# Inverse norms by one cubic step and one Newton round, their bound applied where they are multiplied in

### What does this kernel compute?

```python
def l2norm(t):
    return t / jnp.maximum(jnp.linalg.norm(t, axis=-1, keepdims=True), 1e-12)
...
qkv = x @ Wqkv
q, k, v = jnp.split(qkv, 3, -1)            # 16 heads of 64 channels
q = l2norm(q) * qs
k = l2norm(k) * ksc
q = q * cos * scale + rotate_half(q) * sin * scale
k = k * cos * inv + rotate_half(k) * sin * inv
out = local_attention(q, k, v)             # window of 32, softmax
return out.reshape(b, n, INNER) @ Wo
```

### Which lines change?

The three Newton rounds become one cubic step (y = r (1.875 - 1.25 u + 0.375 u^2) with u = r^2 s) and one Newton round. The maximum of the sums with 1e-24 ahead of them is gone; in its place the spread inverse norms are held at no more than 1e12 where they are multiplied in, by scalar_tensor_tensor instructions with min and mult, of which each takes one half (128 x 512) of the queries or keys. A tile `rn_kept` of 128 x 128 in SBUF is added.

```diff
--- before.py
+++ after.py
@@ -104,7 +104,7 @@
 
 
 RSQRT_MAGIC = float(0x5F3759DF)
-RSQRT_STEPS = 3
+NORM_MOST = 1.0e12
 
 SETUP = [
     "dta_re", "dta_im", "turns", "text_mask", "context_mask", "wave_j_whole", "cos_turns", "cos_whole", "cos_frac", "sin_turns", "sin_whole", "sin_frac",
@@ -355,6 +355,7 @@
 
         xsT = sb("xsT", [D, T])
         rnT = sb("rnT", [128, T])
+        kept = sb("rn_kept", [128, T])
         nm = sb("nm", [T, NH])
         psums = sb("psums", [T, NH])
         rsum = sb("rsum", [T, NH])
@@ -1684,36 +1685,44 @@
                 dve.wait_ge(done["ss"], n + 1)
                 dve.wait_ge(done["kr"], n)
                 dve.wait_ge(done["qr"], n)
-                sums, step = bank["ss"], bank["ss_step"]
-                dve.tensor_scalar(sums, sums, 1e-24, None, ALU.max).then_inc(dve_own.sem, dve_own.step("done"))
+                sums, step, r = bank["ss"], bank["ss_step"], rnT[:]
+                dve.tensor_scalar(r.bitcast(I32), sums.bitcast(I32), -0.5, RSQRT_MAGIC, ALU.mult, ALU.add).then_inc(dve_own.sem, dve_own.step("done"))
                 dve.wait_ge(dve_own.sem, dve_own.turn)
-                dve.tensor_scalar(rnT[:].bitcast(I32), sums.bitcast(I32), -0.5, RSQRT_MAGIC, ALU.mult, ALU.add).then_inc(dve_own.sem, dve_own.step("done"))
-                for i in range(RSQRT_STEPS):
-                    dve.wait_ge(dve_own.sem, dve_own.turn)
-                    dve.tensor_tensor(step, rnT[:], sums, ALU.mult).then_inc(dve_own.sem, dve_own.step("done"))
-                    dve.wait_ge(dve_own.sem, dve_own.turn)
-                    dve.scalar_tensor_tensor(step, step, -0.5, rnT[:], ALU.mult, ALU.mult).then_inc(dve_own.sem, dve_own.step("done"))
-                    dve.wait_ge(dve_own.sem, dve_own.turn)
-                    ins = dve.scalar_tensor_tensor(rnT[:], step, 1.5, rnT[:], ALU.add, ALU.mult)
-                    if i < RSQRT_STEPS - 1:
-                        ins.then_inc(dve_own.sem, dve_own.step("done"))
-                ins.then_inc(done["newt"], 1)
+                dve.tensor_tensor(step, r, sums, ALU.mult).then_inc(dve_own.sem, dve_own.step("done"))
+                dve.wait_ge(dve_own.sem, dve_own.turn)
+                dve.tensor_tensor(kept[:], step, r, ALU.mult).then_inc(dve_own.sem, dve_own.step("done"))
+                dve.wait_ge(dve_own.sem, dve_own.turn)
+                dve.tensor_scalar(step, kept[:], 0.375, -1.25, ALU.mult, ALU.add).then_inc(dve_own.sem, dve_own.step("done"))
+                dve.wait_ge(dve_own.sem, dve_own.turn)
+                dve.tensor_tensor(step, step, kept[:], ALU.mult).then_inc(dve_own.sem, dve_own.step("done"))
+                dve.wait_ge(dve_own.sem, dve_own.turn)
+                dve.scalar_tensor_tensor(r, step, 1.875, r, ALU.add, ALU.mult).then_inc(dve_own.sem, dve_own.step("done"))
+                dve.wait_ge(dve_own.sem, dve_own.turn)
+                dve.tensor_tensor(step, r, sums, ALU.mult).then_inc(dve_own.sem, dve_own.step("done"))
+                dve.wait_ge(dve_own.sem, dve_own.turn)
+                dve.scalar_tensor_tensor(step, step, -0.5, r, ALU.mult, ALU.mult).then_inc(dve_own.sem, dve_own.step("done"))
+                dve.wait_ge(dve_own.sem, dve_own.turn)
+                dve.scalar_tensor_tensor(r, step, 1.5, r, ALU.add, ALU.mult).then_inc(done["newt"], 1)
 
             def queries_normed(n):
 
                 dve.wait_ge(done["kr"], n + 1)
                 dve.wait_ge(done["qaddA"], n + 1)
                 dve.wait_ge(done["qaddB"], n + 1)
-                q = turns_of[n % 2][:, 1:3, :].rearrange("p k (c t) -> p k c t", t=T)
-                dve.tensor_tensor(q, q, spread(n, "qr").unsqueeze(1).to_broadcast([128, 2, 4, T]), ALU.mult).then_inc(done["qn"], 1)
+                for i in range(1, 3):
+                    q = chunks(turns_of[n % 2][:, i, :])
+                    ins = dve.scalar_tensor_tensor(q, spread(n, "qr"), NORM_MOST, q, ALU.min, ALU.mult)
+                ins.then_inc(done["qn"], 1)
 
             def keys_normed(n):
 
                 dve.wait_ge(done["kr"], n + 1)
                 dve.wait_ge(done["kaddA"], n + 1)
                 dve.wait_ge(done["kaddB"], n + 1)
-                k = turns_of[n % 2][:, 5:7, :].rearrange("p k (c t) -> p k c t", t=T)
-                dve.tensor_tensor(k, k, spread(n, "kr").unsqueeze(1).to_broadcast([128, 2, 4, T]), ALU.mult).then_inc(done["kn"], 1)
+                for i in range(5, 7):
+                    k = chunks(turns_of[n % 2][:, i, :])
+                    ins = dve.scalar_tensor_tensor(k, spread(n, "kr"), NORM_MOST, k, ALU.min, ALU.mult)
+                ins.then_inc(done["kn"], 1)
 
             def normed(n):
```

### What does the profiler show before the change?

How to read it: one execution, slowest core, us unless ns; L and a number is a source line. 1 busy time by engine, 2 the same in 40 slices (tenths; PEclk the granted TensorE clock), 3 DMA queues, 4 the chain that set the end, 5 groups by cost and what they waited for, 6 DMA issues and landing times.

```text
span 453.7 us, 10685 instructions; the slowest of 8 cores (447.5 to 453.7 us)
## 1 busy us (share of the span) xinstructions
PE 359.8 (79%) x3900; PEld 290.1 (64%) x3912; DVE 289.0 (64%) x751; ACT 257.0 (57%) x806; POOL 177.2 (39%) x187
## 2 busy tenths in 40 slices
PE   0041895789878586989898989898989898989887
PEld 0020745679677465867676768685858686868686
DVE  0777759354454845767676767575757575757562
ACT  4942212156663414576766767675858494949462
POOL 0009101624330141638472727272725353444400
PEclk9999998599989959999999999999999999999999
DMA  3999000000000600000060006000600060000000
GB/s 81 296 304 342 3 0 1 1 1 2 1 1 7 233 0 2 1 2 1 1 239 2 1 1 241 1 1 1 239 2 1 1 237 3 2 2 1 1 8 7
DMA packets 4327, 25.82 MB, mean 57 GB/s; under 512 B 971, under 2 KB 2228, under 8 KB 3252
## 3 DMA queue, kind: packets, MB, share of 16 engines
q1 hardware_dynamic: 4276, 25.14, 16.4%
HBM read 25.01 MB, written 0.13 MB: 55 GB/s over the span
## 4 chain that ended last, share of the span: by engine, by line
PE 30%; issue 23%; DVE 22%; ACT 18%; POOL 4%; DMA 1%; POOLq 0%; DVEq 0%; SPq 0%; ACTq 0%
ACT arena L1365 11%; PE pAB L1031 5%; PE pC L1084 5%; DVE arena L1680 4%; ACT arena L1358 3%; DVE pC L1695 2%; DVE pC L1693 2%; PE pD L1007 2%; PE pAB L925 2%; PE pAB L1025 2%; DVE rnT L1697 2%; DVE nm L1749 2%; PE pAB L1109 2%; PE pC L823 2%; PE pC L1077 2%
## 5 line engine op out<-in xcount | busy, mean ns | idle before, releaser
L656 POOL TENSOR_TENSOR arena<-arena,rsum 128x512 f32<-128x512 f32 x44 | 45.8, 1042 | 104.7 <-DVE rsum L1765 104.7
L1365 ACT ACTIVATE arena<-pAB,nm 128x128 f32<-128x128 f32 x192 | 68.6, 395 | 19.1 <-DVE nm L1749 19.1
L650 POOL TENSOR_TENSOR arena<-arena 128x512 f32<-128x512 f32 x48 | 60.1, 1273 | 18.4 <-DVE arena L1680 18.4
L1749 DVE TENSOR_REDUCE nm<-pAB 128x4 f32<-128x512 f32 x48 | 31.6, 683 | 37.8 <-PE pAB L1031 37.8
L1365 ACT ACTIVATION_READ_ACCUMULATOR arena<-pAB,nm 128x1 f32 x192 | 45.0, 234 | 0.0
L1327 ACT COPY arena<-pC 128x512 f32<-128x512 f32 x24 | 13.9, 578 | 52.0 <-PE pC L1084 52.0
L1680 DVE TENSOR_TENSOR arena<-pC,tables 128x1024 f32<-128x1024 f32 x26 | 30.7, 1220 | 6.1 <-ACT arena L1358 6.1
L763 PE MATMUL pAB<-ident_sb,XD 128*128 128x128 f32 x2 | 0.9, 447 | 38.2 <-DVE XD L176 28.8
L1077 PE MATMUL pC<-xsT,WL 128*128 128x128 f32 x208 | 26.6, 283 | 2.6 <-ACT xsT L1350 2.6
L1680 DVE TENSOR_TENSOR arena<-pD,tables 128x1024 f32<-128x1024 f32 x22 | 25.9, 1220 | 4.0 <-issue 3.4
L1120 PE MATMUL pAB<-ident_sb,arena 128*128 128x128 f32 x192 | 27.6, 276 | 0.5 <-POOL arena L656 0.3
(11 more groups left out here) (329 smaller groups left out, 897.0 us busy)
## 6 DMA issues: line engine op xcount, KB each, us to landing
WL<-w_l SPq DMA_DIRECT2D x6, 2624.0 KB, 11.5
arena<-mw SPq DMA_DIRECT2D x1, 2048.0 KB, 17.3
WL<-mw SPq DMA_DIRECT2D x1, 2048.0 KB, 22.3
W<-w SPq DMA_DIRECT2D x1, 972.0 KB
R<-r SPq DMA_DIRECT2D x1, 840.0 KB, 7.5
W<-w SPq DMA_DIRECT2D x1, 568.0 KB, 9.6
rope_sb<-rope SPq DMA_DIRECT2D x1, 384.0 KB
B<-l_b SPq DMA_DIRECT2D x1, 384.0 KB
```

Of the source, the lines that this page charges most:

```text
L650: pool.tensor_tensor(r[:, 4 * x + 1 + half, :], r[:, 4 * x + 1 + half, :], r[:, 4 * x + 3 * (1 - half), :], ALU.add).then_inc(done[f"{name ...
L656: pool.tensor_tensor(prob[:, in_group(g), :], prob[:, in_group(g), :], rsum[:, in_group(g)].unsqueeze(2).to_broadcast([T, 4, T]), ALU.mult ...
L1365: ins = act.activation(prob[:, h, :], group(g)[:, 128 * (h % 4):128 * (h % 4) + 128], ACT.Exp, bias=nm[:, h:h + 1], accum_out=psums[:, h:h ...
L1749: dve.tensor_reduce(nm[:, in_group(g)], chunks(group(g)), AX.X, ALU.max, negate=True).then_inc(done[f"neg{g}"], 1)
```

### What were the times without the change?

| | |
|---|---|
| median of 3 runs | 453.58 us (453.5 to 487.6) |
| the profiled execution | 455.45 us |
| its span, slowest core (core 0) | 453.7 us |
| spans of the other cores | 447.5 to 452.4 us |
| TensorE's mean granted clock, core 0 | 0.966 of full speed |
| busy: TensorE, VectorE, ScalarE, GpSimd | 79%, 64%, 57%, 39% |

### What was expected?

Two nearly equal paths, VectorE's multiplications and inversion and ScalarE/TensorE's transposes, outputs and projections, were taken to bound each round. Eleven rounds (-0.1) and the start (-0.37) gave about -0.5 us: 453.1 us, range 450.3 to 456.6.

### Faster or slower?

Run time stayed within half a per cent, down by 0.36%.

| | before | changed |
|---|---|---|
| median of 20 runs | 453.78 us | 452.28 us |
| ratio of the times | | 0.9964 (95% interval 0.9954 to 0.9975) |
| the profiled execution | 455.45 us | 452.85 us |
| its span, slowest core | 453.7 us (core 0) | 451.1 us (core 3) |

The change makes the kernel faster by 1.6 us (1.1 to 2.1). Predicted were 0.5 us. A second measurement gave 0.9948 (0.9932 to 0.9965), 2.4 us (1.6 to 3.1).

What follows compares the result with a forecast made beforehand.

Steps and rivals of the forecast that it cites:

- The inversion leads, but the projection is as late; 0.15 us of 0.66 reach `attended`.: Ahead of `attended`: TensorE's projection caps the gain of the 0.66 us shorter inversion at 0.15 us a round.
- Rival A: At `attended`: the projection does not hold it back, all 0.66 us count, 447.5 us; chance 0.1.
- D: In the inversion: instructions from and to SBUF are longer, so nothing is saved there, 455.3 us; chance 0.03.
- Instructions 0.33 us apart, nine of them; tensor_scalar on SBUF unknown.: In the inversion: 9 dependent instructions in place of 11, 0.66 us less; one tensor_scalar reading `rn_kept` had no row.
- A half lets its follower start after 0.61 us and ends after 0.69; +0.08 each.: In the queries' and keys' normalisings: two overlapping halves cost +0.08 us ahead of `normed` and +0.08 ahead of the scores.
- Rival B: In the normalisings: the halves do not overlap, +0.30 us a round, 456.9 us; chance 0.12.
- The keys release the scores.: Ahead of TensorE's scores: the keys' normalising is the last wait met, 0.18 us before, so its +0.08 us counts.
- rival C: Ahead of the scores: gate matmuls and TensorE's issue release them, hiding the keys' +0.08 us, 452.2 us; chance 0.18.
- Sum of a round -0.01 us.: One loop round: -0.15 + 0.08 - 0.02 + 0.08 = -0.01 us; over eleven rounds -0.1 us.
- such a hitch: In single rounds: a changed instruction stream may move or repeat a 0.32 us delay, some 0.3 us each way.
- The first inversion gives -0.53 + 0.16.: In the start: `values(0, 1)` comes 0.53 us earlier, the two normalisings cost 0.16, together -0.37 us.
- Total 0.5 us.: Whole kernel: -0.1 us from eleven rounds and -0.37 from the start, about -0.5 us, 453.1 us.

Runs made afterwards that it cites:

- one more: Changed kernel with one dependent instruction more in the inversion (the maximum with 1e-24 put back), 10 in all; ratio to the kernel before 0.9981.
- three more: Changed kernel with three dependent instructions more in the inversion (a second Newton round), 12 in all; ratio to the kernel before 1.0110.
- keys in the idle time: Changed kernel with the maximum back, queries' normalising whole, keys' in two tensor_tensor, the first between `normed` and `normed_out`; ratio to the kernel before 0.9852.
- the inversion alone: Changed kernel with each normalising again one tensor_tensor of 128x1024 and no bound on the inverse norms; ratio to the kernel before 0.9944.
- the halves alone: Kernel before with its 11-instruction inversion, only the normalisings cut in halves with the bound; ratio to the kernel before 1.0022.

### Why was the prediction right, and which steps missed?

- *The inversion leads, but the projection is as late; 0.15 us of 0.66 reach `attended`.* Right, to 0.01 us: the gap went from 0.19 to 0.04, "one more" is free, "three more" costs 0.47, and a later projection is paid in full. Rival A (447.5 us) is out, and so is D (455.3), as the inversion did get shorter.
- *Instructions 0.33 us apart, nine of them; tensor_scalar on SBUF unknown.* Right: the first inversion takes 2.92 us in place of 3.58, two steps of 0.33 less. The tensor_scalar that reads `rn_kept` takes 295 ns.
- *A half lets its follower start after 0.61 us and ends after 0.69; +0.08 each.* The direction and rate are right. Measured are +0.06 ahead of `normed`, 686 ns for a half, and together +0.12 us at the band (0.14 in the prediction's sum, 0.12 by the 5.55 us among its signs). Rival B does not hold: two halves of 0.69 us take 1.29 us together. The prediction set the Trainium skill ("VectorE: DVE Perf Modes", section "The DRAIN you can't avoid") against the overlap, but took only half of it: the section states that the next instruction does not start until the pipeline is empty, and then that one that is not held starts earlier. These halves, with no wait between them, follow the second part: 0.60 us apart at a length of 0.69. The advice of the Trainium skill to keep the number of instructions small ("VectorE: DVE Perf Modes", section "Rules for kernel authors") is borne out all the same: the second instruction costs some 0.06 us.
- *The keys release the scores.* Right, and shown only by "keys in the idle time": the load follows them by 0.17 to 0.18 us in the rows of every kernel shown, in that one even ahead of the gate matmuls' end. The measured time does not tell this: 452.28 us is nearer to rival C's 452.2 than to the forecast's 453.1, and rival C is wrong. It came that close by the start and the clock, which neither of them had right.
- *Sum of a round -0.01 us.* Measured -0.04, from 23.07 to 23.03: -0.15 at the gap and +0.11 behind it. Over the eleven distances -0.1 was predicted and -0.53 measured: ten times -0.04, -0.30 for the one late round of the earlier trace rows, which did not come back, +0.11 for the last distance (the first `attended` of its pair comes earlier by the gap, the second does not), and +0.06 for one round that is 0.06 longer than the rest. The prediction had put such a hitch at 0.3 us "each way".
- *The first inversion gives -0.53 + 0.16.* This term was mis-sized. Measured from the first inversion's start to the first scores: -0.54, made of -0.67 and +0.13. The cap of 0.53, "when TensorE is free", was the idle time shown in the earlier trace rows. It was read on one core, at the lower clock, and from the modelled end of the transposes: there the next matmul starts before that end, and at the full clock the wait was longer (1.13 us on core 6). So the whole 0.67 us came through.
- *Total 0.5 us.* Measured are 1.6. The traces account for 1.1 us; for the rest the prediction had no term, and it is likely, not shown, that it comes from the clock in the start. The change is three times as large as forecast, and the forecast of the time holds because all its terms are small beside the 453 us. The chances (0.95 for no more than 2%) and the range held.

### What carries over to other kernels?

A chain of waits shows one releaser. Before a shortened step is booked as a gain, look for the other wait of the instruction behind it and when it was met; here that cut 0.66 us to 0.15. Then look where an engine waits anyway and move work into that time: the same arithmetic in VectorE's two idle stretches, ahead of `attended` and ahead of `normed_out`, was worth 6.7 us, where the change itself gave 1.6 to 2.4. And an end of a matmul in the profile is no floor for what follows it: twice here a cap that I had read from one was too tight. Last, read an idle time that is to cap a gain on more than the slowest core: here it was 0.53 us on one and 1.13 on another.

### What did the runs show of the hardware?

- VectorE has short hitches that come with the program, and not with the data or the core. In "the inversion alone" the distance from the second to the third `attended` is 23.26 to 23.29 us on all eight cores, where 22.92 is usual; VectorE starts the second pair of multiplications 0.35 us later than in the round after it. The late round and the one behind it, core 0:

```profile
228.36 0.17 DVE L1770 RECIPROCAL rsum<-psums 128x4 f32<-128x4 f32 x1
229.30 2.36 DVE L1681 TENSOR_TENSOR arena<-pD,tables 128x1024 f32<-128x1024 f32 x2 [0.77 <-issue]
```

```profile
251.64 0.17 DVE L1770 RECIPROCAL rsum<-psums 128x4 f32<-128x4 f32 x1
252.22 2.36 DVE L1681 TENSOR_TENSOR arena<-pD,tables 128x1024 f32<-128x1024 f32 x2 [0.42 <-issue]
```

  The kernel before has one of 0.3 us in another place, "three more" one of 0.27 us in its tenth distance, each on all cores in the same round; the changed kernel and "the halves alone" have none of that size. TensorE has them too: in single rounds of single cores the scores start 0.15 us late. What they are is open.
- Independent VectorE instructions overlap by 0.08 to 0.09 us (0.69 us long, 0.60 apart; 1.22 long, 1.14 apart), dependent ones of 128x128 do not (0.29 us long, 0.33 apart).
- The weights of a matmul can load up to 0.23 us before the matmuls ahead of it end by their records, which are modelled (284.02 against 284.25 in "the keys in the idle time").
- TensorE's clock had fallen on all 80 profiled cores before the first inversion began. With the inversion's 9 to 12 instructions it differed how long it stayed down (10.2 us on four cores, at most 6.8 on thirteen) and whether it fell again at the first scores.
